# Loads in the order of use, each held until the preceding one is in; first queries by heads

## The diff under test

SyncE loads x ahead of the norm weights. It no longer loads the first piece at once: pieces 0 to 2 wait for the second gathered weight, pieces 3 to 5 for the first cached keys, 6 to 8 for the first cached values, and the rest for the gather of groups 2 and 3. The rows of the cache hold the keys of two groups and then their values, and the first gather is made in two parts, keys and values; two chunks of the values are gathered after layer 1 has its first result, two after the norm of the first new key. The query pieces of groups 0 and 1 hold two heads each with all 512 inputs, where they held all four heads with 256 inputs each, and the first two heads are projected ahead of the turn of the cached keys. In VectorE's order the rotation of the new key and of the queries goes ahead of the low part of the cached keys, and in ScalarE's the split of the first values goes behind two exponentials.

```diff
@@ -160,7 +160,7 @@
         ld_x, ld_ids, ld_norm, ld_freq, ld_b3 = (sem(n) for n in ("ld_x", "ld_ids", "ld_norm", "ld_freq", "ld_b3"))
         ld_w0, ld_w1, ld_a, ld_b = [sem("ld_w0_0"), sem("ld_w0_1")], [sem("ld_w1_0"), sem("ld_w1_1")], sem("ld_a"), sem("ld_b")
         ld_ring = [sem(f"ld_ring{n}") for n in range(SLOTS)]
-        ld_kv = [sem(f"ld_kv{n}") for n in range(NGATHER)]
+        ld_kv, ld_first_keys = [sem(f"ld_kv{n}") for n in range(NGATHER)], sem("ld_first_keys")
         st_out = sem("st_out")
 
         const_set, id_made, key_made, ids_scaled, ids_made = (
@@ -219,10 +219,13 @@
 
         def cached(g, which):
 
-            lo = (g % PER_GATHER * 2 + which) * D
+            lo = (which * PER_GATHER + g % PER_GATHER) * D
             return cache[:, g // PER_GATHER, :, lo:lo + D]
 
-        def cache_in(eng, g):
+        def keys_in(eng, g):
+            eng.wait_ge(ld_first_keys if g < PER_GATHER else ld_kv[g // PER_GATHER], 16 * LC)
+
+        def values_in(eng, g):
             eng.wait_ge(ld_kv[g // PER_GATHER], 16 * LC)
 
         def wo_split(g, h):
@@ -280,23 +283,26 @@
                     if was == "kv":
                         sp.wait_ge(kv_done, wg + 1)
                     elif was == "q":
-                        sp.wait_ge(q_done, q_count(wg)) if wg < PLAIN else sp.wait_ge(wq_lo[wh], wg + 1 - PLAIN)
+                        sp.wait_ge(q_done, q_count(wg, wh)) if wg < PLAIN else sp.wait_ge(wq_lo[wh], wg + 1 - PLAIN)
                     else:
                         sp.wait_ge(wo_lo[wh], wg + 1)
                 sp.dma_start(ring[:, i % SLOTS, :], pieces[i, :, :]).then_inc(ld_ring[i % SLOTS], 16)
 
             sp.dma_start(ids_sb[:, :, :], ids).then_inc(ld_ids, 16)
             sp.dma_start(ifreq, inv_freq).then_inc(ld_freq, 16)
+            sp.dma_start(x0t[:, :], x_t).then_inc(ld_x, 16)
             sp.dma_start(nw[:, :, :], norm_w).then_inc(ld_norm, 16)
-            sp.dma_start(x0t[:, :], x_t).then_inc(ld_x, 16)
-            load(0)
-
-            sp.wait_ge(ld_w0[1], 16)
-            for i in range(1, 3):
+            sp.wait_ge(ld_w1[1], 16)
+            for i in range(3):
                 load(i)
-
-            sp.wait_ge(l1_done, KC)
-            for i in range(3, len(ORDER)):
+            sp.wait_ge(ld_first_keys, 16 * LC)
+            for i in range(3, 6):
+                load(i)
+            sp.wait_ge(ld_kv[0], 16 * LC)
+            for i in range(6, 9):
+                load(i)
+            sp.wait_ge(ld_kv[1], 16 * LC)
+            for i in range(9, len(ORDER)):
                 load(i)
             sp.wait_ge(mask_made, 1)
             sp.dma_start(b3_sb[:, :], b3.partition_broadcast(P)).then_inc(ld_b3, 16)
@@ -334,17 +340,26 @@
             for h in range(2):
                 gather(w1_sb[:, h * PIECE:(h + 1) * PIECE], w1[h], 1, ld_w1[h])
 
+            half_row = PER_GATHER * D
+            for c in range(LC):
+                gather(cache[:, 0, c, 0:half_row], kv[0][0], PAGES_AT + c, ld_first_keys)
+
             def gather_cache(n, c):
                 gather(cache[:, n, c, :], kv[n], PAGES_AT + c, ld_kv[n])
 
-            chunks = [(n, c) for n in range(NGATHER) for c in range(LC)]
+            chunks = [(n, c) for n in range(1, NGATHER) for c in range(LC)]
 
             def gather_caches(count):
 
                 for _ in range(count):
                     gather_cache(*chunks.pop(0))
 
-            gather_caches(LC)
+            def gather_first_values(cs):
+                for c in cs:
+                    gather(cache[:, 0, c, half_row:], kv[0][1], PAGES_AT + c, ld_kv[0])
+
+            pool.wait_ge(l1_done, 1)
+            gather_first_values(range(2))
 
             def wq_low(g, h):
                 pool.wait_ge(wq_hi, 2 * (g - PLAIN) + h + 1)
@@ -398,6 +413,7 @@
 
                 if n == -1:
                     key_norm()
+                    gather_first_values(range(2, LC))
                     query_norm(0, 0)
                     gather_caches(LC)
                 elif n == 0:
@@ -502,7 +518,7 @@
                     high(kth[:, g % 2, 0:L], ps_t[0][:, :], kct_hi)
 
                 def values_high():
-                    cache_in(act, n)
+                    values_in(act, n)
                     if has(-2):
                         act.wait_ge(pv_done, n - 1)
                     high(vh[:, par, 0:LC, :], cached(n, 1), v_hi)
@@ -567,10 +583,10 @@
                 elif n == 0:
                     queries_high(0, 1)
                     keys_high(1)
-                    values_high()
                     key_squares()
                     for h in (0, 1):
                         exp(h)
+                    values_high()
                     for h in range(2):
                         wq_high(2, h)
                     normalise()
@@ -843,9 +859,9 @@
                     nc.vector.tensor_tensor(acc[:, :], ps_o[:, :], acc[:, :], ALU.add).then_inc(y_added, 1)
 
                 if n == -1:
+                    key_rotation()
+                    query_rotation(0)
                     keys_low()
-                    query_rotation(0)
-                    key_rotation()
                     queries_low(0)
                     new_key_low()
                     query_rotation(1)
@@ -1016,7 +1032,7 @@
 
                 def cached_keys(g):
 
-                    cache_in(pe, g)
+                    keys_in(pe, g)
 
                     if g > 2:
                         pe.wait_ge(pt_lo, NCH * (g - 2))
@@ -1028,27 +1044,28 @@
                         last = nc.tensor.transpose(ps_t[0][:, c * P:(c + 1) * P], cached(g, 0)[:, c, :], ident[:, :])
                     last.then_inc(kct_done, 1)
 
-                def queries():
+                def queries(parts=None):
 
                     if has(-2):
                         pe.wait_ge(ot_lo, n - 1)
                     elif has(0):
                         pe.wait_ge(q_rot, q_count(n))
                         pe.wait_ge(q_sq, q_count(n))
-                    for part in range(q_parts(n + 1)):
+                    for part in parts or range(q_parts(n + 1)):
                         at = q_heads(n + 1, part)
                         if n == 0 and part == 0:
                             pe.wait_ge(qt_lo, q_count(0))
                         for k in range(KC):
-                            w = slice(k % 2 * C + at.start, k % 2 * C + at.stop)
                             if n + 1 < PLAIN:
-                                if k % 2 == 0:
-                                    piece_in(pe, "q", n + 1, k // 2)
+                                if k == 0:
+                                    piece_in(pe, "q", n + 1, part)
                                 if n == -1:
                                     pe.wait_ge(x2_made, k + 1)
-                                last = nc.tensor.matmul(q_bank(n + 1, part), x2t[:, cols(k)], piece("q", n + 1, k // 2)[:, w],
+                                w = slice(k * C // 2, (k + 1) * C // 2)
+                                last = nc.tensor.matmul(q_bank(n + 1, part), x2t[:, cols(k)], piece("q", n + 1, part)[:, w],
                                                         start=k == 0, stop=k == KC - 1)
                                 continue
+                            w = slice(k % 2 * C + at.start, k % 2 * C + at.stop)
                             if k % 2 == 0:
                                 if n + 1 == PLAIN:
                                     pe.wait_ge(x2_lo, k // 2 + 1)
@@ -1137,8 +1154,9 @@
 
                 if n == -1:
                     new_keys()
+                    queries((0,))
                     cached_keys(0)
-                    queries()
+                    queries((1,))
                     queries_turn(0)
                     new_key_turn()
 
@@ host side @@
+    wq_by_heads = flip(np.asarray(L2_cond_Wq).reshape(N, 2, G // 2 * D, C))
...
-    cache = np.stack([np.asarray(L2_cond_k_cache), np.asarray(L2_cond_v_cache)], axis=3)
-    cache = cache.reshape(PAGES * PSIZE, NGATHER, PER_GATHER * 2 * D)
...
+    cache = np.stack([np.asarray(c).reshape(PAGES * PSIZE, NGATHER, PER_GATHER * D) for c in (L2_cond_k_cache, L2_cond_v_cache)], axis=2)
...
```

More of the change, by code:

```diff
@@ L1290 @@
     w3 = halves(flip(L3_cond_W))
-    by_kind = {"q": lambda g, h: wq[g, :, h], "kv": lambda g, h: wkv[g], "o": lambda g, h: wo[g, :, h], "w3": lambda g, h: w3[:, h]}
-    cache = np.stack([np.asarray(L2_cond_k_cache), np.asarray(L2_cond_v_cache)], axis=3)
-    cache = cache.reshape(PAGES * PSIZE, NGATHER, PER_GATHER * 2 * D)
+    by_kind = {"q": lambda g, h: wq_by_heads[g, h] if g < PLAIN else wq[g, :, h], "kv": lambda g, h: wkv[g], "o": lambda g, h: wo[g, :, h], "w3": lambda g, h: w3[:, h]}
+    cache = np.stack([np.asarray(c).reshape(PAGES * PSIZE, NGATHER, PER_GATHER * D) for c in (L2_cond_k_cache, L2_cond_v_cache)], axis=2)
     lora_a = flip(np.asarray(L3_cond_lora_As).transpose(0, 2, 1)).reshape(NL3 * P, KC * RANK)
@@ L1303 @@
         "pieces": np.stack([by_kind[kind](g, h) for kind, g, h in ORDER]),
```

(6 more changed lines are left out.)

## What the kernel has to compute

```python
x = x + einsum('bsi,boi->bso', x, W0[id0])                 # layer 0, gathered weight
x = x + einsum('bij,bkj->bik', x, W1[id1])                 # layer 1, gathered weight
q = rope(rmsnorm((x @ Wq.T).reshape(B, S, 32, 128), qw))   # layer 2
k = rope(rmsnorm((x @ Wk.T).reshape(B, S, 8, 128), kw))
v = (x @ Wv.T).reshape(B, S, 8, 128)
k_all = concatenate([k_cache[block_table], k])             # 512 + 128 keys
v_all = concatenate([v_cache[block_table], v])
p = softmax(where(valid, q @ k_all.T / sqrt(128), -1e30))
x = x + (p @ v_all).reshape(B, S, 4096) @ Wo.T
x = x + x @ W3.T + b + 2 * (x @ A[id3]) @ Bm[id3]          # layer 3
```

## Where the time went without the edit

| | |
|---|---|
| timed, median of 3 (lowest to highest) | 194.27 us (193.69 to 194.29) |
| profiled execution, its own time | 177.79 us |
| its span on the slowest core (core 3) | 176.0 us |
| busy in the span: PE, VectorE, ScalarE, GpSimd | 94%, 78%, 71%, 58% |
| granted TensorE clock | 0.998 to 1.000 of full speed on every core |
| DMA: moved, mean rate | 29.67 MB, 169 GB/s |
| chain that ended last: PE, VectorE, DMA | 64%, 14%, 12% |

### Its profile

How to read it: one execution, slowest core, us unless ns; L and a number is a source line. 1 busy time by engine, 2 the same in 40 slices (tenths; PEclk the granted TensorE clock), 3 DMA queues, 4 the chain that set the end, 5 groups by cost and what they waited for, 6 DMA issues and landing times.

```text
span 176.0 us, 3012 instructions; the slowest of 8 cores (173.4 to 176.0 us)
## 1 busy us (share of the span) xinstructions
PE 164.6 (94%) x990; PEld 144.6 (82%) x990; DVE 136.9 (78%) x316; ACT 125.6 (71%) x292; POOL 101.8 (58%) x103
## 2 busy tenths in 40 slices
PE   5976989968999999999999999999999999999983
PEld 5966968847878898889898989898989887878983
DVE  2722448397997999999699969996999498898932
ACT  2030136589899899869986998699869687889330
POOL 6770017588968625991499145815490629758860
PEclk9999999999999999999999999999999999999999
DMA  3999789999777909997639773557353413200001
GB/s 30 278 312 307 244 264 305 310 338 205 258 146 215 224 21 236 246 253 219 160 105 228 223 191 97 176 136 196 86 190 130 119 47 119 64 0 0 4 0 60
DMA packets 9023, 29.67 MB, mean 169 GB/s; under 512 B 1392, under 2 KB 1776, under 8 KB 9008
## 3 DMA queue, kind: packets, MB, share of 16 engines
q1 hardware_dynamic: 7056, 22.99, 46.6%
q0 software_dynamic: 1952, 6.49, 13.4%
HBM read 29.21 MB, written 0.26 MB: 167 GB/s over the span
## 4 chain that ended last, share of the span: by engine, by line
PE 64%; DVE 14%; DMA 12%; issue 4%; ACT 4%; POOL 1%; SPq 0%; DVEq 0%; ACTq 0%
PE ps_t L1096 7%; PE ps_a L203 7%; PE ps_a L205 7%; PE ps_a L204 7%; PE ps_a L1088 7%; DMA ring<-in_pieces 6%; DMA probs<-in_w,rows_at 4%; PE ps_s L203 4%; PE ps_s L205 4%; PE ps_s L204 4%; PE ps_o L203 3%; PE ps_o L205 3%; PE ps_o L204 3%; DVE probs L761 2%; DVE wol L672 2%
## 5 line engine op out<-in xcount | busy, mean ns | idle before, releaser
L513 ACT ACTIVATE probs<-probs,shift 128x640 f32<-128x640 f32 x32 | 26.8, 837 | 6.4 <-DVE shift L761 6.4
L761 DVE CUSTOM_DVE_ANT_0 probs<-ps_s,mask,rq 128x640 f32<-128x640 f32 x32 | 26.9, 877 | 1.5 <-PE ps_s L205 1.0
L311 POOL TENSOR_TENSOR wol<-ring,woh 128x1024 fp32r<-128x1024 f32 x7 | 20.8, 2968 | 11.6 <-ACT woh L465 11.3
L672 DVE TENSOR_TENSOR ptl<-ps_t,pth 128x512 fp32r<-128x512 f32 x37 | 24.6, 686 | 2.4 <-ACT pth L465 2.4
L311 POOL TENSOR_TENSOR wql<-ring,wqh 128x1024 fp32r<-128x1024 f32 x9 | 22.2, 2475 | 5.6 <-ACT wqh L465 5.6
L465 ACT ACTIVATE pth<-ps_t 128x512 fp32r<-128x512 f32 x37 | 21.2, 599 | 4.9 <-PE ps_t L1096 4.9
L380 POOL TENSOR_TENSOR kss_e<-kss,eps 128x1 f32<-128x1 f32 x8 | 2.1, 263 | 38.6 <-ACT junk L538 38.6
L1096 PE MATMUL ps_t<-ident,probs 128*128 128x128 f32 x148 | 21.1, 273 | 0.2 <-DVE ptl L672 0.2
L203 PE MATMUL ps_s<-kth,qth 128*128 128x384 f32 (+1 forms) x64 | 20.2, 316 | 0.9 <-DVE qtl L672 0.9
L1096 PEld LDWEIGHTS ps_t<-ident,probs 128*128 128x128 f32 x148 | 17.8, 140 | 3.9 <-DVE ptl L672 0.6
L205 PE MATMUL ps_s<-kth,qtl 128*128 128x384 f32 (+1 forms) x64 | 19.9, 312 | 0.0
(11 more groups left out here) (186 smaller groups left out, 442.1 us busy)
## 6 DMA issues: line engine op xcount, KB each, us to landing
ring<-in_pieces SPq DMA_DIRECT2D x42, 512.0 KB, 5.3
x0t<-in_x_t SPq DMA_DIRECT2D x1, 256.0 KB
cache<-in_kv,rows_at POOLq DMA_INDIRECT x16, 6.8
b_sb<-in_b SPq DMA_DIRECT2D x1, 256.0 KB, 5.8
out<-x1t SPq DMA_DIRECT2D x2, 128.0 KB, 1.8
qsin<-in_norm_w SPq DMA_DIRECT2D x1, 128.0 KB
probs<-in_w,rows_at POOLq DMA_INDIRECT x4
tables<-in_inv_freq SPq DMA_DIRECT2D x1, 32.0 KB, 3.4
```

The lines of the kernel that those rows point to most:

```text
L311: return pool.tensor_tensor(out_ap, in_ap, hi_ap.bitcast(F32), ALU.subtract).then_inc(s, 1)
L513: nc.scalar.activation(row, row, ACT.Exp, bias=shift[:, par, h:h + 1], scale=-1.0, accum_out=rows[:, par, h:h + 1]).then_inc(exp_done, 1)
L672: return nc.vector.tensor_tensor(out_ap, in_ap, hi_ap.bitcast(F32), ALU.subtract).then_inc(s, 1)
L761: last = nc.vector.tensor_tensor_reduce(probs[:, par, h, :], ps_s[:, at_s:at_s + KEYS], mask[:, :], rq[:, par, h:h + 1], 3.0e38, ALU.add, ...
```

## Forecast, written ahead of the run

The prediction took DMA waits to bound the part the change acts on; 1.15 (TensorE no longer waiting) + 0.8 (smaller first-layer gaps) - 0.5 (late second-stage pieces) gave 1.5 us gained, so 192.8 us, between 190.6 and 195.4.

## Timing with the edit

Slower: a run takes 2.9% more time than it did.

The changed kernel is slower: the ratio of its time to that of the kernel before is 1.0292, with a 95% interval of 1.0241 to 1.0343. The median of its ten runs is 183.86 us.

The account below looks back on a forecast made before the run.

Parts of the forecast that it names:

- What bounds the stage: First 25 us: the kernel waits for DMA, its engines busy 0.98 and 0.96 of the windows from 10 to 20 us.
- the weights would be in at 13 to 14 us: First two layers: with one piece and the first values out of their way, all weights land at 13 to 14 us.
- The 0.8 us expected from smaller gaps of TensorE in the first layer: First layer: TensorE's gaps, 1.2 us of them at 12.99, may shrink, worth some 0.8 us.
- Three pieces in near 20, so that TensorE no longer waits: After the weights: three pieces take 5.5 to 6.6 us; TensorE runs back to back to 23.8 instead of 24.95, gaining 1.15.
- the half megabyte it freed for the weights: Start of the queue: one piece (0.5 MB), with the first values 1.0 MB or 3.1 us, leaves the weights' way.
- 1.15 + 0.8 us of gain: Before the first scores: 1.15 us from TensorE no longer waiting, 0.8 us from smaller first-layer gaps.
- the second-stage pieces "just in time": Pieces waiting for the first values land near 33.6, before ScalarE's query split at 35.5 moved forward two microseconds; 0.5 us taken off.
- The other side as told: Values in at 32.5, pieces at 39, ScalarE stalls before the next query split; about 2 us later, 196.3; slower 0.22.
- The absolute time: Whole kernel: 192.8 us, the difference carried over in microseconds because the profiled span (176.0) is shorter than the timed runs.

## Review

### Why the prediction was wrong

**The main cause.** The change makes the kernel 2.9% slower because SyncE holds ring pieces 6 to 8, among them the query weights of group 2, until the first cached values are in. On the slowest core that was at 32.57 us, and the last query piece was in at 41.03; ScalarE waits for these pieces (2.75 and 1.87 us), the split of group 1's queries stands behind them in its order, TensorE idles 5.72 us where it idled 0.91, and it then runs for a few microseconds at half the clock. With this hold alone taken out the ratio to the kernel before went from 1.0292 to 1.0041. With such a hold alone added to the kernel before (the pieces from 6 on leave only when the new keys of group 1 are projected) it was 1.0299.

**The account of one core.** Core 4 took 173.8 us before and 182.3 after, 8.5 us more. Its first scores start 1.44 us later (28.43 instead of 26.99). The idle time ahead of the scores of group 1 is 4.81 us longer (5.72 - 0.91). Together these are 6.25 us, and the scores of group 1 do start 6.24 us later (44.42 instead of 38.18). From 44.42 to about 50 us the core runs at the lower level, 1.2 GHz, and takes twice as long for its matmuls, which is some 2.8 us. The sum, 9.1, is 0.6 above the 8.5 measured.

**What bounds the stage: right in part.** The prediction said that the first 25 us wait for DMA, which held, and that the weights would be in at 13 to 14 us; they were in at 14.94. It had read the 7.71 us of the chain before as the wait for the weights of both layers. What held SyncE there was the second half of layer 0's weight alone, and in the changed kernel the second half of layer 1's took 7.62 us, so the gather that released SyncE took as long as the one before. That the weights go first does help layer 1, but little: the new keys could start 0.3 us earlier in the mean of the eight cores (each core's last layer 1 matmul ended 1.2 us earlier to 0.3 later). The 0.8 us expected from smaller gaps of TensorE in the first layer did not come: on core 3 the gap of 1.21 us is one of 1.19 after the change, and on core 1 the longest grew from 0.67 to 1.19.

**Three pieces in near 20, so that TensorE no longer waits: failed.** The first of them, with the weights of the first new keys, was in at 21.14 on the slowest core, and the first new keys started 0.3 to 3.9 us later than before on all cores. Before, the first of the three had been loaded at the very start; the prediction counted the half megabyte it freed for the weights and left out that the first consumer now waits for it. The first scores start at 28.42 us in the mean, 1.0 us later than before, where 1.15 + 0.8 us of gain were forecast (the 1.15 is 1.05 by its own terms, as 20.1 and twice 1.9 are 23.9, a small slip). On core 7 the late start is the larger part of the loss: its first scores start 3.93 us later (30.63 instead of 26.70), and its span grew by 6.3 us. The kernel's time is set by its slowest core, and there the late start is 1.44 us. With the first piece loaded at once and the hold on 6 to 8 gone, they start at 26.65, and the ratio is 0.999.

**The step that failed worst: the second-stage pieces "just in time".** The prediction had pieces 6 to 8, held for the first values, come in just in time, and took off 0.5 us for them. It had the last gathers of the values leave GpSimd near 25 and land near 27. They left at 26.01 and SyncE was released at 32.57, 6.6 us later. The 2 us of its sum had no row behind them; the rows it had gave 7.7 us, and it used them only for its other side. The later query piece then took 8.47 us and not 6.6. The gathers for groups 2 and 3 had left GpSimd at 28.4 to 32.2 us and were under way beside them, which fits in size but is not tested: the three pieces alone, 1.57 MB, are 6.0 us at the 263 GB/s of the window from 35 to 40 us, and with all of the gathers' 1.05 MB they would be 10.0, both estimates; the 8.47 measured lie between. The Trainium skill, DMA: Bandwidth & Descriptors, section Queues, rings and completion order, says that a DMA engine takes packets from its queues in turn; the trace agrees in so far as the piece took longer, 8.47 us, while the gathers of the other queue were under way, though no run here leaves the gathers out.

**The other side as told: right in kind, too small.** For the case that the kernel gets slower, the prediction named ScalarE's wait in order ahead of the next query split, and the values in at 32.5 (32.57 measured), and put it at 2 us of loss in all; the loss was 5.2 us, 2.9% of 178.5. What it left out was a later start instead of an earlier one, pieces that take longer, and the clock: TensorE idle for 5.72 us is followed by matmuls at half speed. With the gap filled by matmuls whose results nothing reads, the clock stayed at 1.00 on all cores from 40 to 50 us, at a ratio of 1.0216. The Trainium skill, TensorE: Matmul & The Clock Gate, section What's actually happening, describes a gate that sets one of two clock levels by how busy the array has been; the trace agrees, with 0.50 after the idle time and 1.00 where it was filled. How much of the loss is the clock's is not settled: the intervals of 1.0216 and 1.0292 overlap, and on seven cores the fill outlasted the wait and held up the scores itself.

**The absolute time: wrong.** The forecast of 192.8 us was built on the 194.27 us of the timed runs and took their distance to the profiled run for a part of the kernel. The runs that the ratio rests on took about 178.5 us for the kernel before, close to its profiled 177.79. The distance of 16.5 us itself should have been read as a warning.

**Where the gain went.** Even with both faults mended, the hold gone and the first piece loaded at once, the change did not gain: 0.999, with an interval of 0.9952 to 1.0027. The start is 0.8 us earlier in the mean, but two of the four cores that start earliest wait for the query weights of group 2 again (3.40 and 3.58 us of TensorE's idle time), and one of them is the slowest core, which sets the time. On that core the DMA engines are busy for 1.02, 1.01 and 0.98 of the windows of 5 us from 20 to 35 us, so no idle time is left there for an earlier landing. Why the other two early cores hardly wait (0.96 and 1.27 us) is not shown.

### What to carry to other kernels

Holding a transfer until another is in stops the queue for the whole of that other's landing, and can leave the DMA engines partly idle in between (here 0.62 of their time busy and 153 GB/s, where they had been at 0.98 and 301): move a load forward by its place in the order, and hold it only on something that is surely over before the load is needed. Before a hold is added, add up the issue of what it waits for, its landing under load, and the held load's own landing beside whatever else leaves then, and set the sum against the time of the first instruction that needs it, on the engine that executes in order. Take a load off the front of the queue only if its first consumer is not the next thing to run.

### What the runs showed of the hardware

A TensorE gap of some 3 to 6 us ahead of the scores of group 1 was followed, on every core that had one, by a stretch at the lower clock level (granted clock 0.50 to 0.84 from 40 to 45 us), and the same length of time filled with matmuls was not (1.00). A gap of 3.93 us ahead of the first new keys, with the hold taken out, had this effect too: eight matmuls took 3.78 us instead of 1.93 to 1.99. The length of a gap alone does not decide it: in the changed kernel the same eight took 1.99 us behind a gap of 3.25 us on core 4, and 3.55 behind one of 1.91 on core 6. The long gap is not the only way there: on one core of the kernel without the hold, two gaps of 1.35 and 0.91 us, with little work between them from 38 to 41 us, were followed by a clock of 0.50 from 42 to 45 us; another core with like gaps (1.43 and 0.91 us) in the kernel with both mended kept 1.00. So a late transfer can be paid twice, once as the wait and once as slower matmuls after it.
